# A table of rows for the attention stage, with casts, a tail scaling and input loads moved

## What was changed

A table, `X_TURN`, says which input tiles each row transposes: eight ahead of the row in rows 0 to 11, none in rows 12 to 15, two per row in rows 16 to 19, and so on. From it follow the row in which a tile's statistics are taken (two rows earlier), its values (one row later) and its load (one row after the slot's last tile was made). Queries are two units in most rows instead of eight in every fourth. ScalarE copies queries before it normalises tiles instead of after. Tiles 8 and 9 are made before the rows, and three more tiles are loaded ahead of them. Four of layer 1's weight casts go from the rows to the down stages of passes 0 and 1. In pass 4 VectorE scales the tail's P ahead of its wait for silu, and the tail's next products come a slot later; the tail's store, and what SyncE does after it, goes behind the loads of the next pass's inputs.

```diff
+        X_TURN = {n: (n + 8,) for n in range(12)}
+        X_TURN.update({16: (20, 21), 17: (22, 23), 18: (24, 25), 19: (26, 27), 20: (28,), 21: (29,), 22: (30,), 23: (31,),
+                       25: (32, 33), 26: (34, 35), 29: (36, 37), 30: (38, 39)})
+        X_MAKE = {n - 2: us for n, us in X_TURN.items() if n >= 2}
+        V_AT = {n + 1: us for n, us in X_TURN.items() if us[0] < 32}
...
+        Q_AT = {4 * g + i: (g + 1, range(2 * i, 2 * i + 2)) for g in (0, 1, 2, 3, 5) for i in range(4)}
+        Q_AT.update({18: (5, range(0, 4)), 19: (5, range(4, 8)), 24: (7, range(0, 4)), 25: (7, range(4, 8))})
+        MADE_AT = {u: n for n, us in X_MAKE.items() for u in us}
+        X_LOAD = {n: tuple(u for u in range(12, 36) if MADE_AT.get(u - 4, -1) == n - 1) for n in range(32)}
# TensorE, attention rows
-                    if 4 <= n < 28:
-                        x_tile(n + 4)
-                    if 27 <= n < 31:
-                        x_tile(32 + 2 * (n - 27))
-                        x_tile(33 + 2 * (n - 27))
+                    for u in X_TURN.get(n, ()):
+                        x_tile(u)
                     if n:
                         weighted(n - 1)
-                    if 5 <= n < 29:
-                        values(n + 3)
-                    if n < 4:
-                        queries(1, range(2 * n, 2 * n + 2))
-                    elif n % 4 == 3 and n < 31:
-                        queries(n // 4 + 1, range(8))
+                    for t in V_AT.get(n, ()):
+                        values(t)
+                    if n in Q_AT:
+                        queries(*Q_AT[n])
# VectorE, attention
+                x_stats((8, 9))
+                normal([("x", 8), ("x", 9)], 1)
                 for n in range(33):
...
-                    us = (n + 6,) if 2 <= n < 26 else (32 + 2 * (n - 26), 33 + 2 * (n - 26)) if 26 <= n < 30 else ()
+                    us = X_MAKE.get(n, ())
                     if us:
                         x_stats(us)
# VectorE, pass 4
+                    early = scaled_upto(B, i)
+                    for _ in range(tail_slots(i - 1), early):
+                        next(tail)
                     dv.wait_ge(S["silu"], n + 1)
...
-                    tail_pieces(B, i)
+                    if B == TAIL_PASS:
+                        for _ in range(early, tail_slots(i)):
+                            next(tail)
...
+            def scaled_upto(B, i):
+                done = tail_slots(i - 1)
+                if B == TAIL_PASS:
+                    for slot in range(done, tail_slots(i)):
+                        if 13 <= slot < 61 and (slot - 13) % 6 == 4:
+                            return slot + 1
+                return done
...
                     dv.wait_ge(S["t_p"], bt + 1)
+                    yield
                     if bt < 7:
                         products(bt + 1)
-                    yield
# ScalarE, attention
+                normalise(8)
+                normalise(9)
...
+                    us = X_MAKE.get(n, ())
+                    if n in Q_AT:
+                        queries(*Q_AT[n])
                     for u in us:
                         normalise(u)
-                    if n < 4:
-                        queries(1, range(2 * n, 2 * n + 2))
-                    elif n % 4 == 3 and n < 31:
-                        queries(n // 4 + 1, range(8))
# GpSimd, attention and down
-                    if n % 6 == 5:
-                        po.dma_start(out=s_l1w[n // 6][:, :], in_=l1w[n // 6][:, :], max_dma_last_dim=4096
+                    if n % 5 == 3 and n < 25:
+                        po.dma_start(out=s_l1w[n // 5][:, :], in_=l1w[n // 5][:, :], max_dma_last_dim=4096
                                      ).then_inc(S["cast_w"], 16)
-                    if n < 24 and n % 2:
+                    if n < 16 and n % 2:
                         cast_raw(1, n // 2)
...
+                    if B < 2 and j > 5:
+                        cast_raw(1, 8 + 2 * B + j - 6)
# SyncE, attention
-                for t in range(9):
+                for t in range(12):
                     x_load(t)
...
                 for n in range(32):
-                    if n + 9 < 32:
-                        x_load(n + 9)
-                    if 23 <= n < 27:
-                        sp.wait_ge(S["xst"], n + 6)
-                        xf_load(n - 23)
-                    if n == 27:
+                    for u in X_LOAD[n]:
+                        if u < 32:
+                            x_load(u)
+                        else:
+                            sp.wait_ge(S["xst"], u - 3)
+                            xf_load(u - 32)
+                    if n == 26:
# SyncE, from the end of gate_up_plain to down, behind the eight loads of the next pass's inputs
+                if B == TAIL_PASS:
+                    sp.wait_ge(S["t_out"], 1)
+                    for jj in range(4):
+                        rx_load(B, jj)
+                    sp.dma_start(out=tres[:, :], in_=TX).then_inc(S["tres_st"], 16)
+                    sp.wait_ge(S["tres_st"], 16)
+                    chain_constants()
```

More of the change, by code:

```diff
@@ L874, in attention @@
                         dv.reduce_max(NM[:, n % 2:n % 2 + 1], PS[:, 0:nk], axis=AX.X, negate=True).then_inc(S["negmax"], 1)
[L875 to L879, removed]
-                    us = (n + 6,) if 2 <= n < 26 else (32 + 2 * (n - 26), 33 + 2 * (n - 26)) if 26 <= n < 30 else ()
+                    for u in X_TURN.get(n, ()):
+                        x_evac(u)
+                    us = X_MAKE.get(n, ())
                     if us:
@@ L969, in chain_step @@
                 normal(keys, 0 if k < len(chain) else 1)
[L971 to L974, removed]
             def gate_up(B):
@@ L1704, in gate_up_plain @@
                             rx_load(B, jj)
[L1705 to L1711, removed]
             def gate_up(B):
```

## What the kernel has to compute

```python
x = x + ln(attn0(ln(x)));  x = x + ln(ffn0(ln(x)))
x = x + ln(attn1(ln(x)));  x = x + ln(ffn1(ln(x)))

def attn0(x):                       # one head of width 1024, causal
    q, k, v = x @ Wq.T, x @ Wk.T, x @ Wv.T
    return softmax(causal(q @ k.T / 32)) @ v

def ffn(x):                         # hidden width 3072, int32 weights / 127
    return (silu(x @ w_gate.T) * (x @ w_up.T)) @ w_down.T

def attn1(x):                       # 16 heads of 64
    Q, K, Kp = (l2norm(x @ W) for W in (W_Q, W_K, W_Kp));  V = x @ W_V
    A = einsum('bshd,bjhd,bkhd->bshjk', Q, K[:, -32:], Kp[:, -32:]) / 8
    P = softmax(mask(A))            # all masked, so zero, except in the last 32 positions
    Z = einsum('bshjk,bjhd,bkhd->bshd', P, V[:, -32:], V[:, -32:])
    return ln(Z @ W_O + x) * gamma + beta
```

## Where the time went without the edit

| | |
|---|---|
| median of 3 runs | 2682.68 us |
| profiled execution | 2682.36 us, span of its slowest core 2680.8 us |
| cores | 2663.2 to 2680.8 us, granted clock 0.978 to 0.981 |
| TensorE busy | 2493.9 us (93%) |
| VectorE, ScalarE, GpSimd busy | 55%, 33%, 38% |
| chain that ended last | TensorE 76%, DMA 8%, VectorE 7%, issue 4%, ScalarE 3% |
| attention rows, 100 to 650 us | TensorE busy 474.5 of 550 us |

### Profiler output for the unedited kernel

How to read it: one execution, slowest core, us unless ns; L and a number is a source line. 1 busy time by engine, 2 the same in 40 slices (tenths; PEclk the granted TensorE clock), 3 DMA queues, 4 the chain that set the end, 5 groups by cost and what they waited for, 6 DMA issues and landing times.

```text
span 2680.8 us, 40399 instructions; the slowest of 8 cores (2663.2 to 2680.8 us)
## 1 busy us (share of the span) xinstructions
PE 2493.9 (93%) x12461; PEld 1167.4 (44%) x12704; DVE 1464.5 (55%) x3409; ACT 881.7 (33%) x1230; POOL 1012.3 (38%) x686
## 2 busy tenths in 40 slices
PE   5889998879999999999999998889899999999998
PEld 2334443434444444444444443444344444444443
DVE  3144344424446675767667665654667667664443
ACT  2333233322112253245325332443234315422320
POOL 0121122101002575567457620210457556744432
PEclk9989999989999999999999999999899999999999
DMA  9399999945984465446446655943546535633432
GB/s 191 45 185 169 154 169 176 169 120 125 237 224 161 167 199 189 148 163 199 155 161 199 211 166 191 215 136 103 194 147 208 197 136 188 214 143 126 152 115 79
DMA packets 129586, 443.97 MB, mean 166 GB/s; under 512 B 11904, under 2 KB 18048, under 8 KB 129376
## 3 DMA queue, kind: packets, MB, share of 16 engines
q1 hardware_dynamic: 99648, 386.84, 43.2%
q0 software_dynamic: 29728, 54.53, 16.7%
HBM read 397.03 MB, written 134.48 MB: 198 GB/s over the span
## 4 chain that ended last, share of the span: by engine, by line
PE 76%; DMA 8%; DVE 7%; issue 4%; ACT 3%; POOL 1%; SPq 1%; DVEq 0%; another core or an unknown queue 0%; ACTq 0%; POOLq 0%
PE PS L490 29%; PE PS L573 22%; PE PS L525 10%; PE PS L389 3%; PE PS L434 3%; DMA A<-x_in 3%; PE PS L410 3%; PE PS L377 2%; DMA A<-xa 2%; PE PS L367 1%; PE PS L456 1%; DVE BNS L766 1%; DMA s_gu<-A 1%; DMA A<-s_gu 1%; DVE BNS L763 1%
## 5 line engine op out<-in xcount | busy, mean ns | idle before, releaser
L490 PE MATMUL PS<-A 128*128 128x512 bf16 x3948 | 876.1, 380 | 22.3 <-DVE A L981 12.2
L573 PE MATMUL PS<-A 128*128 128x512 bf16 x3009 | 664.6, 379 | 3.7 <-issue 0.5
L490 PEld LDWEIGHTS PS<-A 128*128 128x128 bf16 x4032 | 393.9, 98 | 502.6 <-issue 37.3
L573 PEld LDWEIGHTS PS<-A 128*128 128x128 bf16 x3072 | 299.6, 98 | 357.0 <-issue 2.4
L1470 POOL TENSOR_TENSOR A<-A 128x1024 f32<-128x1024 f32 x64 | 150.4, 2351 | 543.3 <-DVE A L1017 543.3
L525 PE MATMUL PS<-A 128*128 128x512 bf16 x1496 | 335.4, 379 | 3.5 <-issue 1.6
L1412 POOL TENSOR_TENSOR A<-A 128x512 bf16<-128x512 f32 x144 | 183.0, 1271 | 291.5 <-DVE A L938 291.5
L1141 ACT ACTIVATE A<-PS 128x512 bf16<-128x512 f32 (+5 forms) x246 | 174.9, 726 | 335.4 <-PE PS L377 128.6
L1401 POOL TENSOR_TENSOR A<-A 128x1024 f32<-128x1024 f32 x32 | 75.2, 2350 | 539.8 <-ACT A L1184 539.8
L525 PEld LDWEIGHTS PS<-A 128*128 128x128 bf16 x1536 | 147.5, 98 | 177.9 <-issue 6.8
L981 DVE SCALAR_TENSOR_TENSOR A<-PS,A 128x512 f32<-128x512 f32 x144 | 99.6, 691 | 183.8 <-PE PS L490 145.3
(11 more groups left out here) (121 smaller groups left out, 2614.2 us busy)
## 6 DMA issues: line engine op xcount, KB each, us to landing
A<-s_gu SPq DMA_DIRECT2D x144, 896.0 KB, 5.7
A<-x_in SPq DMA_DIRECT2D x64, 512.0 KB, 18.5
A<-xa SPq DMA_DIRECT2D x64, 512.0 KB, 7.1
A<-xc SPq DMA_DIRECT2D x64, 512.0 KB, 7.0
s_gu<-A SPq DMA_DIRECT2D x48, 640.0 KB, 4.7
s_gu<-gu POOLq DMA_DIRECT2D x48, 512.0 KB, 60.4
A<-s_gu SPq DMA_DIRECT2D x96, 256.0 KB, 6.4
xa<-A SPq DMA_DIRECT2D x32, 512.0 KB, 13.4
```

What stands on the lines that cost most here:

```text
L490: ins = pe.matmul(b, A[:, w + cc * 128:w + (cc + 1) * 128], A[:, x + cc * 512:x + (cc + 1) * 512], start=(fresh and cc == 0), stop=(cc == ...
L573: ins = pe.matmul(b, A[:, H0 + hc * 1024 + t * 128: H0 + hc * 1024 + (t + 1) * 128], A[:, WD0 + hc * 1024 + dh * 512: WD0 + hc * 1024 + (d ...
```

## A guess before measuring

TensorE was taken to set the end, its matmuls holding 76% of the chain of waits. The terms -30 - 15 + 28 + 3 - 11 - 8 gave -33 us, from 2682.7 to 2650 us, range 2612 to 2685.

## Measured

The edit hardly moved the run time (+0.33%).

The changed kernel takes 2695.38 us, the median of 21 runs; the kernel before, run beside it, 2687.17 us. The ratio of the two is 1.0033, 95% interval 1.0024 to 1.0041: about 9 us slower, less than 2% either way. (In some executions of either kernel one die runs at a lower granted clock; the ratio leaves those out.)

The account below looks back on a forecast made before the run.

Parts of the forecast that it names:

- the ring: Attention rows 16 to 18: loads issued one add before use, three rounds costing about 40 us against 12 stalled before, 28 lost.
- the gains credited to TensorE's waits for work banks: Attention: value and input work in rows 0 to 3, spread queries and earlier query copies save 30 of 64.7 us.
- the casts: Four weight casts leave attention's late rows for the down stages, helping the 15 us credit there; no cost counted in passes.
- the late loads: Second sequence's late rows: earlier input loads and four casts gone take one 22.82 us load off the path; 15 us saved.
- The early loads: Two more early input loads beside the weights, claimed to cost about 3 us.
- Pass 4: Tail: scaling P before the silu wait saves 11 us; next pass's loads no longer behind the tail's store save 8.
- rows forecast at -14 us: Attention's terms together: -30 for bank waits, -15 for late loads, +28 for rows 16 to 18, +3 for early loads.

## Looking back

### Why the prediction was wrong

It forecast 33 us less and named 2612 to 2685 us; the kernel became 9 us slower, 2695.38 against 2687.17 us (ratio 1.0033). Three of its terms failed: the price of the ring described next, the gains credited to TensorE's waits for work banks, and the casts, which were moved at no cost. Idle time is TensorE's, a stage's length less TensorE's busy time, the mean of eight cores.

- **The main cause of the outcome** is rows 14 to 18 of attention, which took 108.7 us and not 59.2. The table puts each load of input tiles 24 to 28 directly behind the residual add of the row before its use, so that add, load, statistics, output and the next add make a ring, in rows where TensorE has only some 12 us of work to cover a round (12.8, 12.5 and 12.1 us busy in the three rounds on core 3), while weight casts and loads fill the DMA engines (share 0.98 in the first round). The prediction saw this ring and priced it at 28 us: three rounds of some 30 us, with 19.30 us for a load, less TensorE's work and the 12 us that these rows stalled before. That term was mis-sized: idle time there rose from 13.6 to 52.5 us, 38.9 us more. On the slowest core the loads took 27.76, 17.04 and 5.22 us, and the rounds 42.6, 32.4 and 16.3 us. The other 10.5 us of the difference are TensorE work that moved into these rows (45.7 to 56.2 us busy). With the loads issued one row earlier and nothing else changed the rows took 71.2 us with 16.0 us idle, and the kernel 0.8% less than before (ratio 0.992), about 30 us less than the changed one.
- **Loads as slow as the traffic around them**: with the casts moved away from these rows and the loads left in place, the loads took 5.25 to 5.80 us and the rows 71.6 us (a single execution). Ring and contention were both needed. Calling one of them alone the cause would be wrong.
- **The gains credited to TensorE's waits for work banks** (the PSUM banks that transposes, values and queries share), 30 of 64.7 us, failed too. The query waits did fall from 36.5 to 8.5 us, but part of that was counted twice. On core 0, 11.5 of the 64.7 us stood in rows 14 to 18, and are the stall of 12 us that the ring's term subtracts again. Another 16.9 us were a single query wait behind a late input load of 18.10 us, and the late loads had a credit of their own. The waits before the transposes of P stayed (17.3 and 16.9 us). From the start to row 14 idle time fell by 4.9 us only, 51.6 to 46.7: rows 0 to 7 lost 11.9 us, but rows 7 to 14 gained 5.8. The 15 us credited to the late loads did come: idle time in rows 18 to 31 fell by 17.3 us. Outside rows 14 to 18 that is 22 us of idle time, where 45 less 3 were forecast.
- **The four casts moved out of attention** were counted as a help for the rows and as free where they went. This step failed. In the `down` stages of passes 0 and 1 they delayed a weight chunk at the start of the next pass (12.26 us from issue to landing, 5.6 us in the median); passes 1 and 2 took 15.7 us more, per pass 5.3 us of idle time and 2.5 us of busy time for the same matmuls, at a granted clock of 0.90 to 0.92 in the first 43 to 45 us on the slowest core. With the casts put back the passes were at 236 and 235 us again. The move was no net loss, though: back in the rows the casts cost 14.2 us there.
- **The early loads** beside the weights, priced at 3 us, cost about that: TensorE waited 3.2 us for a weight (the mean of eight cores) that had cost it 0.8.
- **Pass 4**: 19 us forecast, 18.9 us measured, and with its edits alone the kernel before became 0.73% faster (ratio 0.9927). Both waits that were named fell: TensorE's at the scaling of the tail's P by 8.4 us, where 11 were forecast, and the one before the next pass's transposes by 10.0, where 8 were.

So rows forecast at -14 us gave +12.5, casts forecast at nothing in the passes gave +15.7, and pass 4 gave what was forecast. Against the forecast the ring cost 11 us more, the credits gave 20 us less and the casts cost 15.7 us in the passes; some 4 us less busy time of TensorE in the rows made up for a little of it.

TensorE's lowered clock is hardly what lengthened rows 14 to 18: on core 3 it had 56.51 us of busy time there at a mean granted clock of 0.86 with the loads earlier, and 55.84 at 0.75 without, the clocks being mixtures of the two levels of 1.2 and 2.4 GHz. Open: a placement of the casts that costs neither rows nor passes was not tried, and the run with the casts moved away from rows 14 to 18 has no interval.

### What to carry to other kernels

When a schedule is rewritten as a table, list for every load what its issue waits for and what stands between its landing and the next issue. If the list closes to a ring within one step, each step pays the whole latency; issuing the load on what it truly needs, here the free slot, and not behind a store that happens to precede it in the queue, gave 30 us back with one line of the table changed. Before adding up credits, check that no wait stands in two of them. Price a load by the rows of the busy stretch in which it will stand, and a transfer that moves by what it delays at its new place as well as by what it frees at the old one.

### What the runs showed of the hardware

A load of 512 KB took from 5.22 to 27.76 us in the same kernel, within 80 us, by what else the 16 DMA engines were doing; a factor of five that the page's median of 15.8 us hides. And a short gap in TensorE's work cost more than itself: in passes 1 and 2 of the changed kernel 5.3 us more of idle time per pass came with 2.5 us more of busy time for the same matmuls, where the granted clock on the slowest core was 0.92 and 0.90 in the first 43 and 45 us, and 1.00 without the casts.
